# TensorE's last two branches as named bodies, with a prefetch hint for the jump to the end

## The chip, the cores and the metric

The kernel runs on the 8 cores of one Trainium2 chip. Each core computes one of the 8 sequences on its own; nothing is exchanged. The metric is the device time in microseconds (us) of the slowest core.

## The reference

Per core x is 512 x 512 in float32. What is computed is a block in which attention and a feed-forward network both read the same normalised input:

```
xn = layernorm(x)
x  = x + attention(xn) + ffn(xn)
attention: 16 heads of 128, rotary embedding, causal softmax, (y / 3) @ Wo.T
ffn: (silu((xn @ gate_w.T) * gate_s) * ((xn @ up_w.T) * up_s)) @ down_w.T * down_s     (1408 inner columns)
```

The three weights of the network hold only -1, 0 and 1.

## The kernel before, in words

Every float32 product is made from parts: a tensor is split into a high part (fp32r) and a low part (the rest), and `products` (L232) multiplies low by high, high by low and high by high, three matmuls, or two where one of the low parts is known to be zero. The weights come in 97 units of 128 x 512, loaded by SyncE in a fixed order, split by ScalarE (high part) and by GpSimd or VectorE (low part). TensorE has one written-out list: projections, scores, transposes and attention for the 16 heads, then the feed-forward network in 11 tiles j of 128 inner columns.

Whether the network's weights have low parts is found out while the kernel runs. The sizes of the low parts are gathered in three flags; `count_low_parts` (L625) sums a flag over the partitions, VectorE writes 1 into `no_low` if there is nothing, and TensorE loads that number into a register and branches on it. Each branch has a clear arm (two matmuls for each product) and a full arm (three). With this reference's weights, all flags are clear. The branches of TensorE, in the order of the program:

- L690, for tile 0's gate and up, inside the last head, and L709, for tile 0's `down`. Both are an `If` with an `Else`; a clear arm ends with a jump over its full arm.
- L716, on the second flag: the clear arm is `first_tiles(False)` (tiles 1 to 5), then the third flag is loaded (L719).
- L720, on the third flag: the clear arm is `other_tiles(False)` (tiles 6 to 10, and the last `down` products of all four row tiles). It ends with a jump to the end of TensorE's program, which also stands in the profile as L720.

Behind that clear arm lie, in this order, the full arm of L720 (`other_tiles(True)`), and the full arm of L716 (`first_tiles(True)` and a second copy of `other_tiles(True)`).

Behind the last matmul, VectorE scales each row tile by `down_s` (L1073), VectorE or GpSimd adds it to `acc` (L1079, L933), and SyncE writes the row tile out (L436, four transfers of 256 KB, each after its waits at L435). SyncE then waits for all four transfers, and all engines meet in a barrier at the end of the block (L239).

Of the kernel before, what the change touches and what calls it, by code (L numbers as in the profile page):

```python
# [235 lines left out]
def build(nc, x_dram, w_dram, ffns_dram, down_dram, const_dram, out):  # L236
    x_tiles = x_dram.rearrange("(t p) d -> t p d", p=P)
    out_tiles = out.rearrange("(t p) d -> t p d", p=P)
    with ExitStack() as ctx:  # L239
# [200 lines left out]
        def _(pe):  # L440
# [152 lines left out]
            def gate_up(j, full):  # L593
                for bank, what, done, ready in zip(gate_up_banks(j), ("gate", "up"), (gate_done, up_done),
                                                   (silu_done, hid_lo)):
                    wait_unit(what, j, 0)
                    if j == 1:

                        pe.wait_ge(acc_done, TT * G)
                    elif j > 2:  # L600

                        pe.wait_ge(ready, j - 1)
                    for k in range(KD):
                        mm = products(pe, bank[:], lambda a: w_of(a, what, j, 0)[:, k * P:(k + 1) * P],
                                      lambda a: xt[:, a, k], k == 0, k == KD - 1, w_lo=full)
                    mm.then_inc(done, 1)

            def down_tile(j, t, full):
                return products(pe, p_down[t][:], lambda a: hid(a, j)[:, t * P:(t + 1) * P],
                                lambda a: w_of(a, "down", j, 0), j == 0, j == J - 1, x_lo=full)  # L610

            def wait_hidden(j):
                wait_unit("down", j, 0)
                pe.wait_ge(hid_lo, j + 1)

            def down(j, full):
                wait_hidden(j)
                for t in range(TT):
                    mm = down_tile(j, t, full)
                mm.then_inc(down_done, 1)  # L620
# [7 lines left out]
            def first_tiles(full):  # L628
                for j in range(J_EARLY, J_FIRST):
                    gate_up(j, full)  # L630
                    if J_EARLY < j < J_FIRST - 1:
                        down(j - 1, full)

                pe.wait_ge(silu_done, J_FIRST - 1)
                count_low_parts(2)
                down(J_FIRST - 2, full)

            def other_tiles(full):
                for j in range(J_FIRST, J):
                    gate_up(j, full)  # L640
                    if j <= J - LAST:
                        down(j - 1, full)

                for tiles in ([0, 1], [2], [3]):
                    for t in tiles:
                        for j in range(J - LAST, J - 1):
                            wait_hidden(j)
                            down_tile(j, t, full)
                    wait_hidden(J - 1)
                    for t in tiles:  # L650
                        down_tile(J - 1, t, full).then_inc(tile_done, 1)
# [61 lines left out]

            pe.wait_ge(lo_counted, 2)
            first_clear = pe.value_load(no_low[0:1, 1:2], min_val=0, max_val=1)
            with pe.If(first_clear):  # L716
                first_tiles(False)
                pe.wait_ge(lo_counted, 3)
                all_clear = pe.value_load(no_low[0:1, 2:3], min_val=0, max_val=1)  # L719
                with pe.If(all_clear):  # L720
                    other_tiles(False)
                with pe.Else():
                    other_tiles(True)
            with pe.Else():
                first_tiles(True)
                pe.wait_ge(lo_counted, 3)
                other_tiles(True)

        @block.scalar
        def _(act):  # L730
# [206 lines left out]
        def _(dve):  # L937
# [57 lines left out]
            def masked_max(s):  # L995

                if s == 0:
                    dve.wait_ge(mask_set, 2)
                for bank, tiles in enumerate(SCORE_ORDER):
                    dve.wait_ge(score_done, 3 * s + bank + 1)  # L1000
                    for i in tiles:
                        _, at, width = SCORE_AT[i]
                        r = ORDER.index(i)
                        added = mask[:, T - width:]
                        if i == 0:
                            nc.vector.tensor_tensor(key_low[:], p_sc[bank][:, at + P:at + 2 * P], added,
                                                    ALU.add).then_inc(key_low_done, 1)
                            dve.wait_ge(key_low_done, s + 1)
                            added = key_low[:]
                        nc.vector.tensor_tensor_reduce(  # L1010
                            out=probs[:, score_cols(i)], in0=p_sc[bank][:, at:at + width],
                            in1=added, scale=-SCALE, scalar=3.0e38, op0=ALU.add, op1=ALU.min,
                            accum_out=neg_max[:, r:r + 1]).then_inc(max_done, 1)
# [231 lines left out]
```

## Time and profile before

| what | value |
| --- | --- |
| median of 3 runs | 333.32 us (333.06 to 334.1) |
| the profiled execution's own time | 333.19 us |
| its span (slowest core, core 5) | 331.3 us |
| spans of the 8 cores | 329.7 to 331.3 us |
| TensorE busy | 322.7 us, 97% of the span |
| VectorE, ScalarE, GpSimd busy | 66%, 63%, 52% |
| moved by DMA | 28.42 MB, mean 86 GB/s |

The span runs from the first to the last instruction of the program on one core; what the measured time holds beyond it (1.9 us here) lies around the program. PE is TensorE's matmuls, PEld its weight loads, and a name with a q behind it (PEldq, SPq) is an instruction that the engine's sequencer handles by itself, such as a branch, a wait or the issue of a DMA. In a view of the DMA, the two lines of 40 places cut the asked stretch into 40 equal slices, and q1 is the queue of the program's own transfers, q8 and q14 the ones by which engines fetch their instructions.

### The profile page before, as it was taken

What the parts mean: (1) busy time and instruction counts of PE and PEld (TensorE: products, weight loads), DVE (VectorE), ACT (ScalarE), POOL (GpSimd) and SP (SyncE); (2) the same over time, 40 slices, a digit from 0 to 9 for tenths busy, and PEclk for the clock granted to TensorE, in tenths of its full rate; (3) what the DMA queues carried; (4) which work ended last, traced back from release to release, by engine and by line L of the source; (5) the groups of instructions that cost most, each with busy time, mean ns of one, the idle gap of its engine ahead of it and who ended that gap; (6) DMA issues with size and microseconds to landing.
All of it is one profiled execution on the core that took longest, in us unless ns stands there. A gap on an engine that the chain in (4) does not pass through costs nothing.

```text
span 331.3 us, 4887 instructions; the slowest of 8 cores (329.7 to 331.3 us)
## 1 busy us (share of the span) xinstructions
PE 322.7 (97%) x1639; PEld 274.8 (83%) x1639; DVE 219.4 (66%) x471; ACT 210.3 (63%) x457; POOL 173.2 (52%) x185
## 2 busy tenths in 40 slices
PE   8799999999999999999999999999999999999993
PEld 7688888888788888888888888888888878878882
DVE  3766858579666665858475656789999965551343
ACT  1657758679856565769474648698888767652320
POOL 2635664566955354496644545788977541310003
PEclk9999999999999999999999999999999999999998
DMA  7733331022850202156302020447536475100003
GB/s 184 232 92 95 99 64 33 32 63 69 185 110 18 67 0 63 34 95 147 108 0 65 3 62 16 134 116 184 140 119 186 109 158 181 32 2 0 0 2 131
DMA packets 15595, 28.42 MB, mean 86 GB/s; under 512 B 1872, under 2 KB 1872, under 8 KB 15568
## 3 DMA queue, kind: packets, MB, share of 16 engines
q1 hardware_dynamic: 15568, 28.07, 32.7%
q8 instruction: 16, 0.26, 0.3%
q14 instruction: 11, 0.09, 0.1%
HBM read 27.01 MB, written 1.05 MB: 85 GB/s over the span
## 4 chain that ended last, share of the span: by engine, by line
PE 78%; issue 11%; POOL 5%; DMA 2%; ACT 1%; DVE 1%; POOLq 0%; SPq 0%; ACTq 0%; DVEq 0%
PE p_o L232 13%; PE p_v L232 13%; PE p_q L232 13%; PE p_k L232 13%; PE p_y L575 8%; PE p_sc L545 7%; PE p_sc L557 5%; POOL w_ring L881 2%; DMA w_stage<-in_w 2%; PE p_y L232 1%; PE p_sc L539 1%; POOL probs L896 1%; PE p_sc L232 1%; PE p_y L499 1%; PE p_v L499 1%
## 5 line engine op out<-in xcount | busy, mean ns | idle before, releaser
L881 POOL TENSOR_TENSOR w_ring<-w_stage,w_ring 128x512 fp32r<-128x512 f32 x60 | 76.7, 1300 | 53.6 <-ACT w_ring L735 52.9
L901 POOL TENSOR_TENSOR swap<-swap,sin 64x512 f32<-64x512 f32 x32 | 41.1, 1287 | 27.6 <-ACT swap L745 27.3
L735 ACT ACTIVATE w_ring<-w_stage 128x512 fp32r<-128x512 f32 x84 | 48.4, 628 | 10.8 <-DMA w_stage<-in_w 10.6
L896 POOL TENSOR_SCALAR probs<-probs,inv_sum 128x512 f32<-128x512 f32 (+1 forms) x64 | 37.3, 601 | 29.4 <-DVE inv_sum L1017 29.4
L755 ACT ACTIVATE probs<-probs,neg_max 128x512 f32<-128x512 f32 (+1 forms) x64 | 35.2, 553 | 26.2 <-DVE neg_max L1010 26.2
L232 PE MATMUL p_q<-xt,w_ring 128*128 128x512 f32 x204 | 49.6, 391 | 0.0
L232 PE MATMUL p_k<-xt,w_ring 128*128 128x512 f32 x204 | 49.2, 389 | 0.0
L232 PEld LDWEIGHTS p_k<-xt,w_ring 128*128 128x128 f32 x204 | 38.3, 188 | 7.9
L1010 DVE CUSTOM_DVE_ANT_0 probs<-p_sc,mask 128x512 f32<-128x512 f32 (+2 forms) x48 | 24.7, 556 | 28.8 <-PE p_sc L545 28.8
L232 PEld LDWEIGHTS p_q<-xt,w_ring 128*128 128x128 f32 x204 | 37.2, 188 | 7.2
L232 PE MATMUL p_o<-w_ring,y 128*128 128x512 f32 x156 | 38.4, 395 | 0.0
L232 PE MATMUL p_v<-w_ring,xt 128*128 128x512 f32 x144 | 36.0, 398 | 0.0
L575 PEld LDWEIGHTS p_y<-probs_t,v 128*128 128x128 f32 x192 | 31.0, 188 | 3.3 <-DVE probs_t L1031 0.2
L232 PEld LDWEIGHTS p_o<-w_ring,y 128*128 128x128 f32 x156 | 28.4, 188 | 5.3
L575 PE MATMUL p_y<-probs_t,v 128*128 128x512 f32 (+2 forms) x192 | 32.3, 318 | 0.0
L232 PEld LDWEIGHTS p_v<-w_ring,xt 128*128 128x128 f32 x144 | 26.1, 188 | 5.1
L545 PE MATMUL p_sc<-qk 128*128 128x512 f32 (+2 forms) x144 | 28.4, 341 | 0.0
L545 PEld LDWEIGHTS p_sc<-qk 128*128 128x128 f32 x144 | 24.8, 188 | 2.9 <-DVE qk L1031 0.3
L1031 DVE TENSOR_TENSOR probs_t<-p_sc,probs_t 128x384 fp32r<-128x384 f32 (+1 forms) x48 | 27.0, 589 | 0.0
L763 ACT ACTIVATE probs_t<-p_sc 128x384 fp32r<-128x384 f32 (+1 forms) x48 | 23.5, 535 | 0.6 <-PE p_sc L557 0.2
L940 DVE TENSOR_TENSOR w_ring<-w_stage,w_ring 128x512 fp32r<-128x512 f32 x24 | 23.3, 976 | 0.3 <-ACT w_ring L735 0.3
L1021 DVE TENSOR_TENSOR p_q<-p_q,cos 64x512 f32<-64x512 f32 x16 | 11.1, 691 | 18.4 <-ACT swap L745 18.3
(145 smaller groups left out, 511.8 us busy)
## 6 DMA issues: line engine op xcount, KB each, us to landing
w_stage<-in_w SPq DMA_DIRECT2D x96, 256.0 KB, 3.2
acc<-in_x SPq DMA_DIRECT2D x4, 256.0 KB, 4.8
out<-acc SPq DMA_DIRECT2D x4, 256.0 KB, 3.0
mask<-in_w SPq DMA_DIRECT2D x1, 256.0 KB, 9.2
down_s<-in_down_s SPq DMA_DIRECT2D x1, 256.0 KB, 4.2
cos<-in_const SPq DMA_DIRECT2D x1, 128.0 KB, 8.8
sin<-in_const SPq DMA_DIRECT2D x1, 128.0 KB, 8.7
gu_s<-in_ffns SPq DMA_DIRECT2D x1, 11.0 KB, 4.1
```

Source lines behind the costliest of these rows:

```text
L232: mm = pe.matmul(out, w(a), x(b), start=start and i == 0, stop=stop and i == len(passes) - 1)
L545: mm = pe.matmul(p_sc[bank][:, at:at + width], qk[:, 0, q_part, i * P:(i + 1) * P], qk[:, 1, k_part, 0:width], start=q_part == LO, stop=k_ ...
L575: mm = pe.matmul(p_y[:, j * P:], v[:, g % 2, v_part, j, h * DH:(h + 1) * DH], probs_t[:, p_part, cols], start=j == first and v_part == LO, ...
L735: nc.scalar.activation(w_part(u, HI), staged(u), ACT.Copy).then_inc(w_hi, 1)
L755: nc.scalar.activation(probs[:, cols], probs[:, cols], ACT.Exp, bias=neg_max[:, r:r + 1], scale=-1.0, accum_out=row_sum[:, r:r + 1]).then_ ...
L763: nc.scalar.activation(probs_t[:, HI, cols], p_sc[bank][:, 0:width], ACT.Copy).then_inc(pt_hi, 1)
L881: nc.gpsimd.tensor_tensor(w_part(u, LO), staged(u), w_part(u, HI).bitcast(F32), ALU.subtract).then_inc(w_lo["pool"], 1)
L896: nc.gpsimd.tensor_scalar(probs[:, cols], probs[:, cols], inv_sum[:, r:r + 1], 1.0, ALU.mult, ALU.mult).then_inc(prob_done, 1)
L901: nc.gpsimd.tensor_tensor(swap[0:2 * ROT, c], swap[0:2 * ROT, c], sin[:], ALU.mult).then_inc(qk_sin[c], 1)
L940: nc.vector.tensor_tensor(w_part(u, LO), staged(u), w_part(u, HI).bitcast(F32), ALU.subtract).then_inc(w_lo["dve"], 1)
L1010: nc.vector.tensor_tensor_reduce(out=probs[:, score_cols(i)], in0=p_sc[bank][:, at:at + width], in1=added, scale=-SCALE, scalar=3.0e38, op ...
L1031: nc.vector.tensor_tensor(to, bank, hi.bitcast(F32), ALU.subtract).then_inc(signal, 1)
```

## The change

Only TensorE's program changes, and only from the branch on the second flag on. The two `If` constructs become four named bodies that are laid out one after the other: the clear arm of the first tiles, the clear arm of the others, the full arm of the first tiles, the full arm of the others. The last is shared: it is reached by a jump from either side, so that one copy of it is gone. A hint stands at the start of the second clear arm, naming its closing jump to the end.

```
             pe.wait_ge(lo_counted, 2)
             first_clear = pe.value_load(no_low[0:1, 1:2], min_val=0, max_val=1)
-            with pe.If(first_clear):
+            pe.br_ne(first_clear, 0, "first_tiles_clear", "first_tiles_full")
+            with nc.body("first_tiles_clear", valid_engines=[mybir.EngineType.PE]):
                 first_tiles(False)
                 pe.wait_ge(lo_counted, 3)
                 all_clear = pe.value_load(no_low[0:1, 2:3], min_val=0, max_val=1)
-                with pe.If(all_clear):
-                    other_tiles(False)
-                with pe.Else():
-                    other_tiles(True)
-            with pe.Else():
+                pe.br_ne(all_clear, 0, "other_tiles_clear", "other_tiles_full")
+            with nc.body("other_tiles_clear", valid_engines=[mybir.EngineType.PE]):
+
+                to_end = pe.mark_branch_hint_location()
+                other_tiles(False)
+                pe.br("tiles_end").branch_hint(to_end)
+            with nc.body("first_tiles_full", valid_engines=[mybir.EngineType.PE]):
                 first_tiles(True)
                 pe.wait_ge(lo_counted, 3)
+                pe.br("other_tiles_full")
+            with nc.body("other_tiles_full", valid_engines=[mybir.EngineType.PE]):
                 other_tiles(True)
+                pe.br("tiles_end")
+            nc.switch_bb("tiles_end")
```

On TensorE, at the seam between the two clear arms (`p_sc`, `p_y` are the banks of the `down` products of tile 4, `p_q` the bank of tile 6's gate product):

```order
 L232 MATMUL p_sc<-w_ring,y 128x512 x6
 L232 MATMUL p_y<-w_ring,y 128x512 x2
-L719 TENSOR_LOAD no_low
-L719 ISA x2
-L720 COMPARE_AND_BRANCH
+L720 TENSOR_LOAD no_low
+L720 ISA x2
+L721 COMPARE_AND_BRANCH
+L724 BRANCH_PREFETCH_HINT
 L232 MATMUL p_q<-xt,qk 128x512 x8
 L232 MATMUL p_k<-xt,qk 128x512 x8
```

The load of the flag and the branch stay where they were, the arm behind the branch is still the clear one, and one instruction, the hint, comes in front of its first matmul.

On TensorE, at the end of the second clear arm, the last matmuls of the run and what lies behind them:

```order
 L232 MATMUL p_y<-v,y 128x512 x2
 L232 MATMUL p_y<-w_ring,y 128x512 x6
-L720 UNCONDITIONAL_BRANCH
+L726 UNCONDITIONAL_BRANCH
+L232 MATMUL p_v<-xt,w_ring 128x512 x12
+L232 MATMUL p_o<-xt,w_ring 128x512 x12
+L232 MATMUL p_q<-xt,v 128x512 x12
+L232 MATMUL p_k<-xt,v 128x512 x12
```

The jump still stands right behind the last matmul and still goes to the end. What it passes over was 553 matmuls of full arms before and is 361 now. The other engines' programs are the same but for line numbers.

## Rows read from the trace of the kernel before

**Rows 1.** The page's busy times and chain that ended last, by engine.
```profile
PE 322.7 (97%) x1639; PEld 274.8 (83%) x1639; DVE 219.4 (66%) x471; ACT 210.3 (63%) x457; POOL 173.2 (52%) x185
...
PE 78%; issue 11%; POOL 5%; DMA 2%; ACT 1%; DVE 1%; POOLq 0%; SPq 0%; ACTq 0%; DVEq 0%
```

**Rows 2.** Timeline of core 5, two stretches: start us, us, engine, line, what.
```profile
324.63 1.52 PE L232 MATMUL p_y<-w_ring,y 128*128 128x512 f32 x6
...
326.46 1.38 SPq L436 DMA_DIRECT2D out<-acc  x2
326.53 0.42 DVE L1073 TENSOR_TENSOR p_y<-p_y,down_s 128x256 f32<-128x256 f32 x1
326.69 0.72 POOL L933 TENSOR_TENSOR acc<-probs,acc 128x256 f32<-128x256 f32 x1 [0.26 <-DVE probs L1073]
```

**Rows 3.** Waits of SyncE from 320 us on, core 5: us in total, times, longest.
```profile
SPq L239 <- DMA out<-acc: 3.1, 1, 3.1
```

**Rows 4.** Instructions of L720, L690 and L709, core 5: ns min/median/max, first and last start.
```profile
L720 PEldq COMPARE_BRANCH  x2: 63/2405/4747, 296.5 to 322.4; - x2
...
L690 PEldq COMPARE_BRANCH  x2: 93/210/327, 250.4 to 250.6; - x2
...
L709 PEldq COMPARE_BRANCH  x2: 69/178/286, 268.2 to 268.5; - x2
```

**Rows 5.** Instructions of L239, core 5, the barrier at the end.
```profile
L239 PEldq DRAIN  x1: 38/38/38, 327.2 to 327.2; - x1
L239 SPq COMPARE_BRANCH  x1: 33/33/33, 330.9 to 330.9; - x1
```

**Rows 6.** DMA of core 5 from 322.7 to 325.0 us.
```profile
q8 instruction: 2, 0.03, 9.5%
```

**Rows 7.** DMA of core 5 from 328.3 to 329.45 us: share and GB/s by slice, queues.
```profile
DMA  3399597995993993997997954421200000000040
...
DMA packets 136, 0.26 MB, mean 228 GB/s; under 512 B 15, under 2 KB 15, under 8 KB 135
...
q8 instruction: 1, 0.02, 5.4%
```

**Rows 8.** DMA of core 5 from 329.45 to 330.5 us.
```profile
DMA  0000050000000050000002000200200200200000
...
q1 hardware_dynamic: 8, 0.01, 5.2%
```

**Rows 9.** Instructions of L436, cores 5 and 7, and DMA of the last transfer on each.
```profile
L436 SPq DMA_DIRECT2D out<-acc x4: 332/340/955, 324.2 to 327.5; - x4
...
DMA to landing us min/median/max: 2.1/3.0/3.4
...
L436 SPq DMA_DIRECT2D out<-acc x4: 332/388/514, 323.7 to 327.0; - x4
...
out<-acc SPq DMA_DIRECT2D x1, 256.0 KB, 2.3
```

**Rows 10.** Core 7: L720, and DMA from 321.7 to 327.2 us.
```profile
L720 PEldq COMPARE_BRANCH  x2: 63/1709/3355, 296.0 to 321.8; - x2
...
q8 instruction: 2, 0.03, 2.4%
```

**Rows 11.** Spans and clocks of the cores.
```profile
core 0: 331.2 us, clock 0.995
...
core 5: 331.3 us, clock 0.997
...
core 7: 329.7 us, clock 0.998
```

**Rows 12.** DMA of core 5 from 296 to 300 us.
```profile
DMA packets 1, 0.02 MB, mean 4 GB/s; under 512 B 0, under 2 KB 0, under 8 KB 0
```

**Rows 13.** Instructions of L614 (waits of TensorE's `down`), core 5.
```profile
L614 PEldq EVENT_SEMAPHORE  x22: 51/51/51, 268.3 to 322.3; - x22
```

**Rows 14.** Core 0: L720, and its last transfer from 327 us on.
```profile
L720 PEldq COMPARE_BRANCH  x2: 63/2152/4241, 296.1 to 322.1; - x2
...
out<-acc SPq DMA_DIRECT2D x1, 256.0 KB, 3.7
```

## The prediction

> **What bounds the kernel now.** I read the busy times and the chain first [rows 1]. TensorE is busy for 322.7 of 331.3 us, and the chain lies on it for 78% of the span. A change of TensorE's branches can therefore reach the time at two places: where it makes the matmuls come later, and in the some 5 us behind the last of them. The timeline shows that tail on core 5 [rows 2]: the last matmul ends at 324.63 + 1.52 = 326.15 us, VectorE and GpSimd finish the last row tile, and SyncE issues the last two output transfers at 326.46 and, by the list of its instructions, at 327.5 us [rows 9]. Then SyncE waits 3.1 us for a transfer to land [rows 3], passes its last branch at 330.9 us [rows 5], and the barrier ends the span at 331.3. So what ends the span is the landing of the last output, and not TensorE.
>
> Next, the branches themselves [rows 4]. Those that fall through to the arm behind them take 63 to 93 ns (first one of each line). Short jumps over a full arm take 286 and 327 ns. The jump to the end is the outlier: it starts at 322.4 us and takes 4.747 us. In that time two packets of the queue of instructions come in [rows 6]; the code behind the jump had to be fetched. TensorE's sequencer reaches its drain in the barrier at 327.2 us [rows 5], 3.7 us before SyncE is through with its wait at 330.9. **Taken as a wait of TensorE, those 4.7 us are hidden completely**: the sequencer goes into the jump while 3.7 us of matmuls are still queued (326.15 - 322.4), and comes out 1.0 us after the last, when SyncE still waits for its transfers. A reader who stops here forecasts no change.
>
> The DMA views say more. The last transfer takes 3.4 us from issue to landing on core 5, the longest of the four, but 2.3 us on core 7 [rows 9]. Between 328.3 and 329.45 us, nearly all of that transfer's packets move, and beside them one more packet of instructions; the 4 near the end of the row of slices and the thinning from slice 25 on show when the others are through [rows 7]: with slices of 0.029 us, by about 329.13 us. Then, from 329.45 to 330.5 us, exactly 8 packets follow, one after the other [rows 8]. The transfer has 128 rows of 2 KB, so each of the 16 DMA engines moves 8. One engine, then, did its whole share after the other fifteen. My reading: this engine was busy with the 16 KB packet of instructions. On core 7 the jump took 3.355 us from 321.8, so it was through at 325.1, and its fetches lie before 327.2 us, two of them [rows 10]; its last transfer met none, landed after 2.3 us, and the core's span is the shortest, 329.7 us [rows 11]. On core 0 the jump ended at 322.1 + 4.2 = 326.3, and the transfer, issued at 327.1 us, took 3.7 us [rows 14]. So a late jump makes a late fetch, since the sequencer, once in the new code, orders the block behind it, and a late fetch sits in the way of the last output.
>
> **The change part by part.**
>
> *The bodies.* The order of the executed instructions stays the same up to the jump. Both branches still fall through to the clear arm, as they did at 63 ns. Nothing is added: 0. The smaller size of what is jumped over, 361 instead of 553 matmuls with their weight loads, leaves the end far away from the jump. I cost this at 0, too; if the end did come within what is already loaded, the effect would be that of the hint.
>
> *The hint.* It stands in front of tile 6's first matmul, near 296.6 us. The trace of before has no such instruction. From below it costs 0, if TensorE has enough queued; from above it costs what the dearest plain branch does, 0.093 us [rows 4]. The nearest rows are the wait instructions of the same sequencer, 51 ns each [rows 13]. The matmuls behind it run without a gap to the end, so a delay there would be paid in full. I take 0.05 us, and keep 0 and 0.1. Its fetch meets no transfer of the program: in 296 to 300 us only one packet moves at all, itself one of instructions [rows 12]. What is behind the hint on TensorE's queue is the gate product of tile 6, and ScalarE waits for that, with its own slack of one whole pair of products.
>
> *The jump.* With its target already there it should cost what the short jumps cost, 0.29 to 0.33 us instead of 4.75. Then the sequencer is in the end's code at about 322.4 + 0.3 = 322.7, not 327.2 us, and waits in the drain until 326.15. It is early at the barrier by 4.8 us instead of 3.7, which is worth nothing. But the fetch of the block behind moves too. It now starts at some 1.2 us behind the end of the jump (328.4 against 327.2; the slices of rows 7 put it in the fourth, 328.4). Moved to about 323.9 us, and 1 us long, it is through by 325: before the last two outputs are issued at 326.46 and 327.5. It then meets the first two, which have over 2 us to spare.
>
> *What that is worth.* The share of the late engine ends in slice 35 of rows 8, at 329.45 + 34 x 0.026 = 330.34 us, against 329.13 for the others: 1.2 us. By issue to landing, core 5 against core 7, it is 3.4 - 2.3 = 1.1 us. From above, core 5 can't well come below core 7, which had no collision: 331.3 - 329.7 = 1.6 us. I take 1.3 us, between the first and the last, because core 7's last issue itself took longer than core 5's (0.514 against 0.332 us [rows 9]), so that its 2.3 us holds a little delay. What is late next is the same landing, now with all sixteen engines together, on whichever core has the latest last matmul.
>
> **The sum.** 333.19 (the profiled execution) - 1.3 + 0.05 + 0 = 331.94. The median of the runs stands 0.13 us above the profiled execution; I leave that in the rounding and forecast 331.9 us, 0.4% less. A measurement of this kernel can tell about 0.3%, 1.0 us, from no change.
>
> **Rivals.**
>
> *A. The hint gives nothing.* The code it brings in is dropped again before the jump, some 26 us later, or the instruction does nothing. For it: between hint and jump, TensorE goes on through its own code and fetches more of it (the packet in rows 12 and the first of the two in rows 6). Against it: nothing in the trace shows how much code is held. Then the jump still takes 4.7 us, the late fetch stays, and only the hint's price is left: 333.2 to 333.3 us. The Trainium skill, in "Runtime: NRT & Kernel Launch", section "Instruction fetch mechanics", says that code is held in a pair of blocks of 256 instructions with purely sequential prefetch, and that a taken branch out of them stalls until its block is fetched. The 4.75 us of the long jump agree with the stall; that a hint changes nothing is what its two blocks would give.
>
> *B. A landing that stays late for another reason.* The collision could be with something else than TensorE's fetch, or the fetch could be ordered when the drain is over (326.15 us) and not when the new code is entered. Then it starts between 326.5 and 327.4, and catches the third or last output for part of its length. For it: on core 7 the jump's end and the end of the matmuls lie close together. The gain is then 0.3 to 0.9 us: 332.3 to 332.9.
>
> *C. Slower: the hinted block takes the place of code that TensorE still needs.* If what is held has no room for both, the fetched end displaces the next block of the arm, and at the next block's border, soon after 298 us, TensorE waits for a fetch as in the long jump. Its price is 4.75 us less what is queued at that moment. The queue held 3.7 us at the end of the arm, but little at its start, where the flag had to be waited for (the branch at 296.5 us is followed by its product at once). It decides once the lead is below 4.7 us, so it always costs: 1 to 4.7 us, middle 2.8: 336.0 us. Against it speaks that TensorE fetches a block well before it needs it.
>
> **How the numbers follow.** My forecast gets 0.61, A 0.18, B 0.11, C 0.10. The forecast's own range is 331.4 (1.6 us gained, no price, run to run spread) to 332.3. A reaches to 333.4. With C and little else left out above, and under 0.08 below, the range is 331.3 to 333.4. Faster by over 0.3% (below 332.3) is my forecast, with a few hundredths of it lost to its weak end and as many won from B: 0.61. Within 0.3% is A and the rest of B: 0.29. Slower is C: 0.10.
>
> **What would show it.** Right: the jump (now L726) takes about 0.3 us; TensorE's drain in the barrier starts near 322.8 us and lasts until the matmuls end; a packet of instructions near 297 us beside the one there was; none after 326 us; no eight stragglers, and the last output lands 2.0 to 2.3 us after its issue on all cores; spans of 329.7 to 330.1 us. The start of tile 6's first matmul moves by under 0.1 us. Wrong: a jump of several us (A), a short jump but a landing still after 3 us (B), or a gap between matmuls behind 297 us (C).

## The result and the profile after

The changed kernel takes 331.87 us (median of 7 runs, 331.72 to 332.7) against 333.2 us (7 runs, 332.72 to 334.1): ratio 0.9956, 95% interval 0.9942 to 0.9971. It is faster by 1.3 us, 0.4%. Medians are over all runs of a kernel; ratios leave out the runs in which the cores of one die had a lower clock and took clearly longer, and of the last pair of experiments below, where one die was granted a clock of 0.98 against 1.00, only cores 0 to 3 are read.

Spans of the cores after [before: rows 11]:

```profile
core 5: 329.5 us, clock 1.000
...
core 7: 330.1 us, clock 1.000
```

The longest span falls from 331.3 to 330.1 us. Core 7, the shortest before, is now the longest, and has not gained: it is the seven others that came down in these two executions.

The page's busy times and the chain by engine, after [before: rows 1]:

```profile
PE 323.5 (98%) x1639; PEld 275.3 (83%) x1639; DVE 219.4 (66%) x471; ACT 210.4 (64%) x457; POOL 173.3 (53%) x185
...
PE 73%; issue 12%; POOL 5%; DVE 4%; ACT 3%; DMA 1%; POOLq 0%; ACTq 0%; DVEq 0%
```

The work is the same, 1639 matmuls. Now the instructions of the jump (L726), the hint (L724) and TensorE's drain in the barrier (L239) on core 7, after [rows 4, 5]; the columns are ns min/median/max, then first and last start in us:

```profile
L726 PEldq COMPARE_BRANCH  x1: 2486/2486/2486, 322.1 to 322.1; - x1
...
L724 PEldq BRANCH_PREFETCH_HINT  x1: 55/55/55, 296.2 to 296.2; - x1
...
L239 PEldq DRAIN  x1: 1232/1232/1232, 324.6 to 324.6; - x1
```

The reader is to see two things. The hint costs 55 ns of the sequencer. And the jump is shorter, but far from 0.3 us: 2.49 us here, and 2.35 to 3.26 us over the eight cores, where it was 3.36 to 5.03. The DMA from 296 to 300 us, after, where the hint stands [rows 12]:

```profile
DMA packets 0, 0.00 MB, mean 0 GB/s; under 512 B 0, under 2 KB 0, under 8 KB 0
```

Nothing is fetched at the hint on this core. On cores 3 to 6 a packet starts 1.1 to 1.2 us behind it, but it is not one more: between 290 and 320 us every core has a single packet of TensorE's code, before and after. Between 321.9 and 325 us, around the jump [rows 6]:

```profile
DMA  0007000000000000000000000000000000028999
...
q8 instruction: 1, 0.02, 1.9%
```

One packet of instructions, in the slice at 322.2 us, 0.15 us after the jump's start, where before there were two on every core but core 7 (rows 6 are core 5's). The late packet, with the code behind the jump's target, is still there, but earlier; from 325.5 to 327 us:

```profile
DMA  9979899597979521200000000000000000001688
...
q8 instruction: 1, 0.02, 5.1%
```

It starts at 325.7 us on core 7 (325.1 to 326.6 over the cores; 326.0 to 328.4 before). The output's transfers and SyncE's wait for the last of them, core 7 [rows 3, 9]:

```profile
L436 SPq DMA_DIRECT2D out<-acc x4: 333/340/430, 323.8 to 327.1; - x4
...
DMA to landing us min/median/max: 2.5/2.7/3.7
```

```profile
SPq L239 <- DMA out<-acc: 2.2, 1, 2.2
```

On core 5, whose last transfer took 3.4 us before, it now takes 2.4, and no packet of instructions starts between its issue and its landing (all queues of the DMA from 326.77 to 329.5 us; the last one started at 326.03 us and took 0.96):

```profile
q1 hardware_dynamic: 247, 0.44, 43.8%
issues: line engine op xcount, KB each, median us to landing
out<-acc SPq DMA_DIRECT2D x1, 256.0 KB, 2.4
```

The trace also holds each of the 16 steps by which a transfer raises its semaphore, one for each DMA engine. They give a measure that is used from here on: the **straggle**, by how much the last of the 16 shares of the last output lands after the fifteenth. Before, by core: 0.61, 1.25, 1.77, 1.85, 1.74, 1.39, 1.40 and 0.08 us. After: 0.11, 0.62, 0.04, 0.02, 0.08, 0.01, 0.34 and 0.49. (On core 0 before, two shares are late, the fifteenth at 3.07 us after the issue, so that its 0.61 understates the delay.)

The straggle shows one of two ways in which the late fetch holds the last output. On cores 2 to 5 after, it is 0.08 us or less, and yet all sixteen shares are late: the first lands 2.00 to 2.30 us after the issue, where it is 1.79 to 1.87 us on all cores of e4_empty_full_arms below, which have no collision. On these four the fetch starts 0.7 to 0.9 us before the last issue and meets the third output, whose last share takes 2.65 to 2.98 us; and the issue of the last output itself takes 0.46 to 0.77 us instead of 0.33. Core 3 (766 ns is its last issue, 3.0 us its third output):

```profile
L436 SPq DMA_DIRECT2D out<-acc x4: 333/388/766, 323.5 to 326.8; - x4
...
DMA to landing us min/median/max: 2.2/2.5/3.0
```

From the end of the last matmul to the last landing it was 4.93 us (median of the cores; core 7 3.66), and is 3.81. That is 1.1 us. The last matmul of the latest core ended at 326.15 us before and ends at 325.95 after, which is the rest of the 1.3, and within what one execution differs from the next (325.75 to 326.48 in the kernels with a hint below).

### The profile page after: what moved, and what is told of

Its sections match the earlier page's. It is cut to its first block, busy times and chain, and to the rows that moved or that the text cites. A ratio compares the mean times of both kernels' runs of the same rounds, so it can differ in the third digit from the quotient of the medians.

```text
span 330.1 us, 4888 instructions; the slowest of 8 cores (329.2 to 330.1 us)
## 1 busy us (share of the span) xinstructions
PE 323.5 (98%) x1639; PEld 275.3 (83%) x1639; DVE 219.4 (66%) x471; ACT 210.4 (64%) x457; POOL 173.3 (53%) x185
## 4 chain that ended last, share of the span: by engine, by line
PE 73%; issue 12%; POOL 5%; DVE 4%; ACT 3%; DMA 1%; POOLq 0%; ACTq 0%; DVEq 0%
PE p_o L232 12%; PE p_v L232 12%; PE p_q L232 11%; PE p_k L232 11%; PE p_y L575 8%; PE p_sc L545 6%; PE p_sc L557 4%; POOL w_ring L888 2%; PE p_o L448 2%; DMA w_stage<-in_w 1%; PE p_y L232 1%; PE p_sc L539 1%; POOL probs L903 1%; ACT w_ring L742 1%; PE p_sc L232 1%
```

## The experiments

Two questions: is it the hint or the layout that shortened the jump, and is it really the fetch behind the jump that held the landing? Each ratio is to the kernel before on the same chip.

**e1_no_hint.** The changed kernel less its hint.

```
-                to_end = pe.mark_branch_hint_location()
                 other_tiles(False)
-                pe.br("tiles_end").branch_hint(to_end)
+                pe.br("tiles_end")
```

> The changed kernel without its hint; the new layout stays (361 instead of 553 matmuls jumped over). Theory 1 (the hint makes TensorE fetch the end's code in place of the next block of its own): without it the jump takes 4.2 to 5.0 us again, two packets of instructions move within 1.2 us of its start, the block behind comes at 327 to 328.4 us, one DMA engine's share of the last output lands late, ratio to before 1.000 (0.998 to 1.002). Theory 2 (the layout did it, the hint is idle): jump 2.4 to 3.3 us as in the changed kernel, one packet near its start, ratio 0.996.

Measured: 333.34 us, ratio 1.0005 (0.9996 to 1.0014). The jump, and the DMA from 322.5 to 325.7 us, on its slowest core, 7:

```profile
L724 PEldq COMPARE_BRANCH  x1: 5036/5036/5036, 322.6 to 322.6; - x1
```

```profile
DMA  0000000000009900000000000000000003988999
...
q8 instruction: 2, 0.03, 6.9%
```

Two packets 0.1 us apart, 5.04 us of jump on this core and 4.37 to 5.03 on six others; core 4, with a single packet at its jump, took 3.80, under the range that I had given. Straggles are 0.62 to 1.72 us on all eight cores. The layout with one copy less does nothing that the interval shows. Theory 1 stands, theory 2 falls.

**e2_hint_two_copies.** The hint with the order and both copies of before: `other_tiles_full` stands behind `other_tiles_clear`, and

```
             with nc.body("first_tiles_full", valid_engines=[mybir.EngineType.PE]):
                 first_tiles(True)
                 pe.wait_ge(lo_counted, 3)
-                pe.br("other_tiles_full")
+                other_tiles(True)
+                pe.br("tiles_end")
```

> The hint alone: named bodies in the order of before, with both copies of the full other tiles, and the hint at the start of the second clear arm. Theory 1: jump 2.4 to 3.3 us, one packet near its start, none after 327, ratio 0.996 (0.994 to 0.998). Theory 2: jump 4.2 to 5.0 us, ratio 1.000.

Measured: 332.0 us, ratio 0.9966 (0.9953 to 0.9979). The jump took 2.7 to 3.6 us, on some cores longer than expected, straggles 0.04 to 0.61. The DMA from 321.9 to 325 us on core 6:

```profile
q8 instruction: 1, 0.02, 2.6%
```

The hint alone does it all, within the intervals.

**e3_shift_60.** The changed kernel, with the borders between TensorE's blocks of code moved: 60 waits for a semaphore long raised.

```
                 for k in range(KD):
+                    if k == 2:
+                        for _ in range(5):
+                            pe.wait_ge(const_set, 4)
                     mm = products(pe, p_qk[c][:], ...
```

> The changed kernel with 60 more wait instructions on TensorE, each long satisfied, spread over the projections of the heads, so that every border between blocks of its code comes 60 instructions, some 7 us, earlier. If a hint is acted on when TensorE comes to such a border: the fetch of the end moves from 322 to about 315 us, the jump takes about 0.3 us, the block behind is fetched near 323 us; landings as undisturbed as in the changed kernel or better, ratio 0.993 to 0.997. If it is acted on at the jump alone: the jump still takes 2.4 to 3.3 us. The added waits should hide behind the queued matmuls (0 to 0.5 us in all).

Measured: 331.79 us, ratio 0.9957 (0.9945 to 0.9969). The jump and TensorE's drain on its slowest core, 6, the DMA from 313 to 317 us, and the output's transfers:

```profile
L729 PEldq COMPARE_BRANCH  x1: 313/313/313, 322.7 to 322.7; - x1
...
L239 PEldq DRAIN  x1: 3467/3467/3467, 323.1 to 323.1; - x1
```

```profile
DMA  0000000000000000000000500000000000000000
...
q8 instruction: 1, 0.02, 1.4%
```

```profile
DMA to landing us min/median/max: 2.0/2.1/2.3
```

Here is the jump that I had predicted: 0.31 us, with its target fetched at 315.2 us, and the code behind fetched at 323.7. Seven cores jump in 0.31 to 0.33 us; on core 1 no fetch came until 321.1 us, and its jump took 2.2. Straggles are 0.05 us or less on those seven. The hint of the changed kernel works, but late, because the border that it acts on lies at the jump. From the last matmul to the landing it is 3.40 us, against 3.81 in the changed kernel; the time does not show this (0.9957 against 0.9956), with the latest core's last matmul at 326.48 us in this execution.

**e4_empty_full_arms.** The bodies of both full arms empty, no hint; leaves out the products with low parts, for weights that have them.

```
             with nc.body("first_tiles_full", valid_engines=[mybir.EngineType.PE]):
-                first_tiles(True)
-                pe.wait_ge(lo_counted, 3)
                 pe.br("other_tiles_full")
             with nc.body("other_tiles_full", valid_engines=[mybir.EngineType.PE]):
-                other_tiles(True)
                 pe.br("tiles_end")
```

> Both full arms of the second and third flag left empty, so that the jump to the end passes over two instructions; no hint. Leaves out the products with low parts for weights that have them. If the late fetch behind the long jump is what held the last landing: jump below 0.4 us, no stragglers, all 16 engines' shares of the last output landed within 0.4 us of each other, ratio 0.995 to 0.996, no better than the changed kernel. If TensorE's own lateness counted as well, it would be clearly below the changed kernel (0.990 to 0.993).

Measured: 332.39 us, ratio 0.9967 (0.9954 to 0.9979), a little above the range that I expected, most of which lies in the interval; the median holds three runs of 372 to 378 us, and without them is 332.01. TensorE's drain and the output's transfers on its slowest core, 2:

```profile
L239 PEldq DRAIN  x1: 3790/3790/3790, 322.3 to 322.3; - x1
```

```profile
DMA to landing us min/median/max: 2.0/2.1/2.3
```

With no far jump there are no straggles (0.01 to 0.05 us), every last issue takes 0.33 us, and it is 3.39 us from last matmul to landing. So this is all that can be had from the jump, and in its trace e3_shift_60 has it (3.40). That TensorE comes to the barrier 4.9 us earlier than before, at 322.3 us, gives nothing beyond that.

**e5_late_jump.** The deciding one: e3_shift_60, whose jump is cheap, with the jump held until the last output is nearly due.

```
                 other_tiles(False)
+                pe.wait_ge(scaled, 5)
                 pe.br("tiles_end").branch_hint(to_end)
```

> The 60 added waits and the hint as in e3_shift_60, and TensorE's sequencer waits for the last scaling of VectorE (near 326.9 us) before it jumps to the end. If the fetch behind the jump's target is what holds the last landing: jump about 0.3 us, but its fetch starts at 327.5 to 328.5 us, one DMA engine's 8 packets follow behind the others, the last share lands 1.0 to 1.8 us behind the fifteenth, ratio to before 0.999 to 1.001. If the cause is another one (the double fetch near 322 us, or the length of the jump): landings together as in e3_shift_60, ratio 0.996.

Measured: 333.04 us, ratio 1.0004 (0.9994 to 1.0014): the gain is gone. The jump and the output's transfers on its slowest core, 2:

```profile
L730 PEldq COMPARE_BRANCH  x1: 331/331/331, 326.9 to 326.9; - x1
```

```profile
L436 SPq DMA_DIRECT2D out<-acc x4: 332/340/431, 324.1 to 327.4; - x4
...
DMA to landing us min/median/max: 2.1/2.3/3.3
```

The DMA from 327.9 to 329.3 us, and from 329.3 to 330.5 us:

```profile
DMA  5309000000639979696794969969683300000000
...
q8 instruction: 1, 0.02, 6.0%
```

```profile
DMA  0100300000400000100100101001000000000000
...
q1 hardware_dynamic: 9, 0.02, 4.7%
```

A jump of 0.33 us, no double fetch, TensorE at the barrier at 327.3 us as before, and yet the picture of rows 7 and 8: one packet of instructions at 328.0 us, and behind the others a trickle of one engine (8 packets and one more). Straggles are 1.12 to 1.59 us on all eight cores. Neither the length of the jump nor the double fetch matters by itself; when the late fetch comes does.

**e6_hint_behind_border.** e3_shift_60 with the hint 20 instructions before the jump instead of at the start of the arm.

```
                 for tiles in ([0, 1], [2], [3]):
+                    if hints is not None and tiles == [3]:
+                        hints.append(pe.mark_branch_hint_location())
```

> As e3_shift_60, with the hint some 20 instructions before the jump, behind the last border between blocks of code. If a hint is acted on only when TensorE comes to a border: no early fetch, the jump takes 3.3 us (one fetch, nothing beside it) and the block behind comes near 326 us. If it is acted on where it stands: a fetch near 320 us and a jump of 0.3 to 1.5 us.

Measured: 332.4 us, ratio 0.9992 (0.9979 to 1.0006). The hint and the jump on core 5, and the DMA from 320.8 to 322.3 us:

```profile
L649 PEldq BRANCH_PREFETCH_HINT  x1: 55/55/55, 321.4 to 321.4; - x1
```

```profile
L731 PEldq COMPARE_BRANCH  x1: 3305/3305/3305, 322.2 to 322.2; - x1
```

```profile
DMA packets 0, 0.00 MB, mean 0 GB/s; under 512 B 0, under 2 KB 0, under 8 KB 0
```

Nothing is fetched within 0.9 us of this hint, and the jumps take 2.8 to 3.5 us: a hint behind the last border does not make the jump short. That it does nothing at all is not shown: on five cores the jump's fetch starts 0.43 to 0.58 us after the jump does, where it is 0.91 to 0.94 on the three others and 0.92 to 0.97 on all cores of e7_shift_no_hint, and no run settles why.

**e7_shift_no_hint.** e3_shift_60 less its hint.

```
-                to_end = pe.mark_branch_hint_location()
                 other_tiles(False)
-                pe.br("tiles_end").branch_hint(to_end)
+                pe.br("tiles_end")
```

> As e3_shift_60 without the hint. The border comes 7 us before the jump, so its fetch (the wrong block) is over when the jump orders the right one. If the jump's 4.7 us were two fetches at once: jump 3.3 us, the block behind fetched near 326 us, stragglers mostly gone, ratio 0.996 to 0.998 with no hint at all. If the hint is what counts: jump 4.2 to 5.0 us, ratio 1.000.

Measured: 332.57 us, ratio 0.9991 (0.9977 to 1.0005), so the ratio that I expected is missed. The trace shows what I expected of it: jumps of 3.3 to 3.7 us with a single fetch, straggles of 0.01 to 0.62, late fetches at 325.4 to 326.6. It also shows what the hint does at the border: here a packet comes at 314.2 to 318.2 us, as on the seven cores of e3_shift_60 (314.3 to 318.1), but a second one follows at the jump. The hint adds no fetch; it changes what the border's fetch brings. The jump on core 6, and SyncE's issues on core 0:

```profile
L727 PEldq COMPARE_BRANCH  x1: 3617/3617/3617, 321.8 to 321.8; - x1
```

```profile
L436 SPq DMA_DIRECT2D out<-acc x4: 332/390/1100, 323.6 to 327.0; - x4
```

From last matmul to landing it is 4.15 us, better than 4.93 and worse than the changed kernel's 3.81. The small straggles do not tell why: on five cores the fetch meets the third output, and the last issue takes 0.73 to 1.10 us, where e3_shift_60, the same kernel with the hint, has 0.33. Of the 0.8 us that the trace gained, the times can neither show nor exclude half: the runs scatter (331.62 to 333.94 among those in the ratio), and the same holds for e6_hint_behind_border, with 4.03 us from last matmul to landing. By the medians, 332.4 and 332.57 against 333.01 for the kernel before on this chip, both look 0.4 to 0.6 us faster; by the ratios, neither is shown to be.

**e8_wait_only.** The control of e5_late_jump: its wait, in e4_empty_full_arms, which leaves the same work out.

```
                 other_tiles(False)
+                pe.wait_ge(scaled, 5)
                 pe.br("tiles_end")
```

> Control of e5_late_jump: the full arms of the second and third flag empty (this leaves out the products with low parts for weights that have them), no hint, and the same wait for VectorE's last scaling before the short jump. If the wait itself cost time: clearly slower than e4_empty_full_arms. If the fetch alone does: as e4_empty_full_arms, shares of the last output landed within 0.4 us of each other, ratio 0.995 to 0.998.

Measured: 332.28 us, ratio 0.9975 (0.9963 to 0.9987). The wait costs nothing that the times show (0.9967 for e4_empty_full_arms, with intervals that overlap): six cores have straggles of 0.05 us or less. The two others make a trial of their own. Their last fetch of code happened to come at 326.95 us (core 2) and 327.38 us (core 4), where the six had theirs before 325 us, and they straggle by 1.13 and 1.59 us. The DMA from 327 to 329 us and the transfers of core 4:

```profile
q8 instruction: 1, 0.02, 4.7%
```

```profile
DMA to landing us min/median/max: 2.0/2.3/3.6
```

The same kernel, in the same execution, with and without the late fetch: 3.6 us on core 4 and 3.2 on core 2, against 2.0 to 2.1 us on the six, from issue to landing.

**e9_shift_30 and e10_changed_again.** 30 waits instead of 60 (`if k == 2 and c == 0`), beside the changed kernel itself.

> The changed kernel with 30 added waits (one projection of each head): the border before the jump comes 3.4 us earlier, which should be enough for the end's fetch of 1 us and the 1.4 us behind it. If the jump's remaining 2.4 to 3.3 us still cost something: jump 0.3 us on nearly all cores, issue to landing of the last output 2.0 to 2.1 us instead of 2.4, ratio 0.3 to 0.4 us below e10_changed_again. If not: equal within 0.2 us.

> The changed kernel itself, on the same chip as e9_shift_30: ratio to before 0.9956 (0.994 to 0.997), jump 2.4 to 3.3 us, one fetch near its start.

Measured: ratio 0.9953 (0.993 to 0.9975) for e9_shift_30, and none that can be used for e10_changed_again, on a chip that gave one die less clock. On cores 0 to 3, e9_shift_30 jumps in 0.31 us on two and in 2.5 and 2.6 us on two; the short ones have 2.0 us from issue to landing and the long ones 2.7 to 3.0. In e10_changed_again all four take 2.8 to 3.4 us, with 2.3 to 2.7 us to landing. Whether a moved border is worth anything in the time over the changed kernel stays undecided; no version was shown to beat it.

## Why the prediction came out as it did

- *What bounds the end.* Right, and shown by e5_late_jump and e8_wait_only: the landing of the last output, held up where a DMA engine first brings in code for TensorE.
- *The time.* 331.9 us forecast, 331.87 measured; gain forecast 1.3 us, measured 1.33. Two errors stand behind this good sum and nearly cancel, so that its closeness is luck; they are in the next three points.
- *"With its target already there it should cost what the short jumps cost"* is the step that failed. The jump took 2.35 to 3.26 us. I took it that a hint fetches where it stands, near 297 us. It did not. The runs show that it is acted on when TensorE comes to a border of its code before the jump, and that this border lies at the jump here: the border's fetch and the jump's own, the two of rows 6, became one. On seven of the eight cores of e3_shift_60, with its earlier border, the jump costs what the step says.
- *The late fetch, "moved to about 323.9 us, through by 325".* Missed for the same reason: it moved to 325.1 to 326.6 us and was through by 327.5. It meets the third output, whose share it holds up, and that reaches the last one: cores 1, 6 and 7 keep straggles of 0.34 to 0.62 us, and on cores 2 to 5 the last issue is slow and all shares land 0.2 to 0.5 us late. Only core 0, with the earliest fetch (325.1 to 326.0 us), is nearly free of it.
- *The gain of 1.3 us.* The forecast of 2.0 to 2.3 us from issue to landing on all cores was too low: 2.2 to 2.7. The full effect, e3_shift_60 or e4_empty_full_arms, is 1.5 us from last matmul to landing, of which the change has 1.1. The sum took core 7 before as a core without a collision. It had one: its fetch ran from 326.0 to 327.15 us, the third output took 2.7 us (2.1 in e3_shift_60), and the slower last issue that I had noted, 0.514 us, is the same mark that cores 2 to 5 bear after. So its 2.3 us was no undisturbed landing; 2.0 to 2.1 is. My sum hit because a half disturbed core stood for the cure, and half disturbed is how far the change came.
- *The price of the hint, 0.05 us.* Too high. From tile 4's first `down` product to tile 6's first gate product it was 294.94 to 296.90 = 1.96 us before (core 5) and is 294.57 to 296.49 = 1.92 after (core 7); over the eight cores, 1.95 to 1.96 before and 1.91 to 1.95 after. The 55 ns pass behind queued matmuls.
- *Bodies and shorter layout at 0.* Right within the interval (e1_no_hint, 1.0005).
- *Rival A* (the hint gives nothing) was nearer in its picture than in its time: no early fetch, a jump of several us. What it had left out is that a jump can become shorter without an early fetch. The Trainium skill's rule in "Runtime: NRT & Kernel Launch", section "Instruction fetch mechanics", that a taken branch to code not at hand stalls for a fetch, agrees with all the far jumps here, 2.2 to 5.0 us against 0.31 with the target there. That prefetch is purely sequential, as the same section of the Trainium skill says, does not hold with a hint: in e3_shift_60 the jump's target was fetched at 315.2 us, 7.5 us before the jump. Its two blocks were not tested: in e3_shift_60 the hinted block is kept from 315 to 322.7 us, with no border between.
- *Rival B* is part of what happened: a late fetch that meets the third output, and a last output that stays late by up to 0.7 us. Its price, a gain of 0.3 to 0.9 us, was too low against the 1.3 measured. *Rival C*: no gap between TensorE's matmuls behind the hint, in no run.

Open: why the fetch that belongs to a border comes at 297 us on some cores and at 300 to 304 on others, in the same execution, and so why on single cores of e3_shift_60 and e9_shift_30 the hint acted late.

## What to carry to other kernels

Here TensorE's code was fetched by the same DMA engines that carry the data. A far jump next to the end of a program is hidden as a wait and can still cost, by a fetch that gets in front of one sixteenth of an output. Look for one engine's handful of packets that trail behind the others, and, where the fetch meets the output before the last, for a last issue that takes longer than the rest. A hint had to stand before the last border of blocks ahead of its jump. The shortest lead that gave a short jump was a fetch of the target 3.3 us before it (core 5 of e3_shift_60); 0.3 us, on core 1, was not enough, and nothing between was seen.

## What the runs showed of the hardware

- A far jump of TensorE in its parts, on the eight cores of e7_shift_no_hint: its fetch starts 0.92 to 0.97 us after the jump, takes 0.9 to 1.3 us for 16 KB, and 1.4 to 1.5 us later the jump is over: 3.3 to 3.7 us. With a second fetch under way at the same time (seven cores before, seven of e1_no_hint), the two take up to 2.4 us, and the jump 4.2 to 5.0.
- With its target fetched ahead by a hint, the jump takes 0.31 to 0.34 us (e3_shift_60 and e5_late_jump), as the short jumps do [rows 4].
- TensorE's code comes in packets of 16 KB, one about every 255 of its instructions: on core 5 before, 215 to 283 weight loads, matmuls and waits started between two such packets, 255 in the mean of the ten intervals up to 252.8 us.
- A 16 KB fetch of code (0.9 to 1.5 us) that starts 0.5 to 1.4 us after the last transfer's issue lets one share straggle by 1.1 to 1.9 us, in the kernel before, e1_no_hint, e5_late_jump and e8_wait_only. One that starts 1.0 us before the issue (core 7 before) lets it straggle by 0.08.
- A fetch that starts 0.5 to 1.0 us before the last issue and holds up the third output (2.65 to 3.37 us to land, against 2.0 to 2.1) goes, on most cores, with a last issue of 0.46 to 1.19 us instead of 0.33, and all sixteen shares land late by about as much (core 7 before, cores 2 to 5 after, and cores of e2_hint_two_copies, e6_hint_behind_border and e7_shift_no_hint). Why the issue waits is open.
